# Mixture-of-experts scatter: five experts into zeroed planes summed on VectorE, three added to the output by DMA

**Profiler page.** How to read it: one execution, slowest core, us unless ns; L and a number is a source line. 1 busy time by engine, 2 the same in 40 slices (tenths; PEclk the granted TensorE clock), 3 DMA queues, 4 the chain that set the end, 5 groups by cost and what they waited for, 6 DMA issues and landing times. The chain is left out here.

```text
span 698.8 us, 7810 instructions
## 1 busy us (share of the span) xinstructions
PE 496.6 (71%) x1968; PEld 321.0 (46%) x1969; DVE 443.9 (64%) x1019; ACT 336.5 (48%) x678; POOL 305.0 (44%) x249
## 2 busy tenths in 40 slices
PE   6998887663455337576989985455997877987781
PEld 4765564431232222122357753344674654755660
DVE  0579999886999999999267764566444343343111
ACT  2889999864344323545399972320323222232130
POOL 4000000001565436785233321212587888888875
PEclk9999999776555557999999996557999999999896
DMA  6413442546503033453000007532133233333332
GB/s 208 124 36 110 136 134 79 191 88 139 218 3 117 11 139 122 143 216 128 2 0 1 1 0 259 110 104 75 34 43 46 42 43 48 39 47 44 39 39 26
DMA packets 46208, 59.16 MB, mean 85 GB/s; under 512 B 10678, under 2 KB 39020, under 8 KB 45404
## 3 DMA queue, kind: packets, MB, share of 16 engines
q1 hardware_dynamic: 27520, 39.72, 17.7%
q0 software_dynamic: 12976, 17.99, 13.2%
q10 hardware_dynamic: 5676, 1.03, 1.0%
HBM read 38.25 MB, written 20.47 MB: 84 GB/s over the span
## 5 line engine op out<-in xcount | busy, mean ns | idle before, releaser
L1738 POOL DMA_INDIRECT out<-xs,work x64 | 100.8, 1575 | 27.3 <-issue 18.9
L1815 ACT ACTIVATE xs<-psum,vec 128x512 f32<-128x512 f32 x64 | 44.0, 688 | 102.9 <-PE psum L1767 101.3
L1220 POOL TENSOR_TENSOR work<-dtx,work 128x544 f32<-128x544 f32 x16 | 20.2, 1267 | 154.4 <-DMA work<-bc_head 154.4
L1715 DVE TENSOR_SCALAR_CACHE_REDUCE work<-psum,first 128x272 f32<-128x272 f32 x64 | 31.9, 499 | 87.0 <-PE psum L1708 87.0
L1728 POOL DMA_INDIRECT work<-x_rows,work x64 | 62.1, 970 | 30.4 <-issue 16.4
L1777 PEld LDWEIGHTS psum<-dt,xs 128*128 128x128 f32 x512 | 68.5, 210 | 3.3 <-issue 0.5
L1777 PE MATMUL psum<-dt,xs 128*128 128x128 f32 x512 | 68.4, 292 | 0.1
L949 ACT ACTIVATE psum<-first,vec 128x544 f32<-128x544 f32 (+1 forms) x28 | 24.9, 889 | 83.0 <-DVE first L1079 83.0
L875 PE MATMUL psum<-work,ident 128*128 128x272 f32 x64 | 34.9, 701 | 41.6 <-POOL work L1241 41.6
L1767 PE MATMUL psum<-work,dt 128*128 128x512 f32 x128 | 59.8, 593 | 0.8 <-DVE work L1718 0.8
L1708 PE MATMUL psum<-first,work 128*128 128x273 f32 x128 | 41.9, 422 | 10.7 <-DVE work L1698 9.5
(11 more groups left out here) (234 smaller groups left out, 1131.8 us busy)
## 6 DMA issues: line engine op xcount, KB each, us to landing
first<-patches_in SPq DMA_DIRECT2D x16, 432.0 KB, 3.6
dt<-w_in SPq DMA_DIRECT2D x2, 2048.0 KB, 10.8
dt_tab<-dt SPq DMA_DIRECT2D x16, 255.0 KB, 3.4
dt_tab<-dtx SPq DMA_DIRECT2D x16, 255.0 KB, 4.0
work<-bc_tab SPq DMA_DIRECT2D x8, 510.0 KB, 6.6
h_save<-work SPq DMA_DIRECT2D x1, 2176.0 KB, 7.7
work<-bc_head SPq DMA_DIRECT2D x2, 1088.0 KB, 12.2
work<-h_save SPq DMA_DIRECT2D x1, 2176.0 KB, 8.5
```

The lines of the kernel that those rows point to most:

```text
L1738: pool.indirect_dma_start(out, bass.IndirectOffsetOnAxis(ap=idx[:, i:i + 1], axis=0), oute[u % 2][:, j, :], None, compute_op=ALU.add).then ...
L1815: nc.scalar.activation(hid[u % 2][:, f, :], bank[f][:, 0:UNIT], ACT.Gelu, bias=vec[:, V_B1 + u // 2 * FT + f:V_B1 + u // 2 * FT + f + 1]). ...
```

**Timings so far.**

| | before |
|---|---|
| median of 3 runs | 704.5 us (701.35 to 705.5) |
| profiled execution, its own time | 700.75 us |
| profiled execution, span | 698.8 us |
| busy in the span: PE, DVE, ACT, POOL | 496.6, 443.9, 336.5, 305.0 us |
| POOL indirect DMAs of the experts | 64 gathers, 62.1 us; 64 scatters, 100.8 us |
| expert units, from 540 to 565 us: PE busy, POOL busy | 20.82 of 25, 20.19 of 25 us |
| mean granted TensorE clock | 0.845 |

**Reference program.**

```python
def _L0_ffn_ref(x, Wr, W1, b1, W2, b2):
    E, F, CAP = (8, 512, 1024)
    ...
    x_flat = x.reshape(N, Dd)
    probs = jax.nn.softmax(x_flat @ Wr, axis=0)
    vals, idx = jax.lax.top_k(probs.T, C)
    selected = x_flat[idx]
    h = jax.nn.gelu(jnp.einsum('ecd,edf->ecf', selected, W1) + b1[:, None, :], approximate=False)
    out_e = jnp.einsum('ecf,efd->ecd', h, W2) + b2[:, None, :]
    weighted = vals[..., None] * out_e
    output = jnp.zeros_like(x_flat).at[idx.reshape(-1)].add(weighted.reshape(-1, Dd))
    return output.reshape(Bb, Tt, Dd)
...
h = concatenate([tokens(x), txt], axis=1)        # 16 x 272 rows of 128
h = h + block(_layernorm(h))
h = h + _L0_ffn_ref(_layernorm(h), ...)
```

**Modification.** The results of the first five experts (units 0 to 9) are written by indirect DMAs without addition into five planes in DRAM, one per expert, each of the output's size. SyncE fills the planes with zeros during the block stage. The residual h goes to a tensor of its own and is loaded into SBUF as a running total; after an expert's two units have landed its plane is loaded in two parts of 128x2176, and VectorE adds each part to the total. When the fifth plane is added, the total is stored to the output, and GpSimd waits for that store before the scatters of units 10 to 15, which add to the output as before. There are five gather buffers instead of three, four further result buffers for units 10 to 13, and five slot tiles beside each unit instead of four, so that all slots are found by unit 10. The gathers of units 12 to 14 stand behind the scatter of unit 9. The wait for all earlier scatters is gone for units 0 to 10. (Some semaphores of earlier stages are merged to make room; left out below.)

```diff
 AHEAD = 3
+SLOTS_BESIDE = 5
+NGATH = 5
...
+PLANES = 5
+PARTS = ((0, 17), (17, 34))
...
+    h_rows = nc.dram_tensor("h_rows", [B * T, P], F32, kind="Internal").ap()
+    planes = [nc.dram_tensor(f"plane{e}", [B * T, P], F32, kind="Internal").ap() for e in range(PLANES)]
...
+        zero_set, zeroed = sem("zero_set"), sem("zeroed")
+        zero_b = view(work, 10752, PARTS[0][1], P)
+
+        def part_of(rows, q):
+
+            lo, hi = PARTS[q]
+            return rows.rearrange("(p j) c -> p j c", p=P)[:, lo:hi, :]
+
+        def zero_sync(sp):
+            sp.wait_ge(zero_set, 1)
+            for plane in planes:
+                for q, (lo, hi) in enumerate(PARTS):
+                    sp.dma_start(part_of(plane, q), zero_b[:, 0:hi - lo, :]).then_inc(zeroed, 16)
...
+            nc.gpsimd.memset(zero_b, 0.0).then_inc(zero_set, 1)
...
-        gath = [m.take(TPU, ROW) for _ in range(3)]
+        gath = [m.take(TPU, ROW) for _ in range(3)] + [view(bigy, 6400 + i * TPU * ROW, TPU, ROW) for i in range(2)]
...
-        oute = [view(bigx, 2600 + (2 * FT + i) * UNIT, TPU, P) for i in range(2)]
+        oute = [view(bigx, 2600 + (2 * FT + i) * UNIT, TPU, P) for i in range(2)] + [
+            view(bigy, 4352 + i * UNIT, TPU, P) for i in range(4)]
+        total = view(work, 0, B * T // P, P)
+        plane_s = view(bigy, 0, B * T // P, P)
...
-        target = {"x": x_rows, "h": out}
+        target = {"x": x_rows, "h": h_rows}
...
-        gathered = [sem(f"gathered{i}") for i in range(3)]
+        gathered = [sem(f"gathered{i}") for i in range(NGATH)]
+        total_in, plane_added, base_out = sem("total_in"), sem("plane_added"), sem("base_out")
+        plane_in = [sem(f"plane_in{q}") for q in range(len(PARTS))]
+
+        def oute_of(u):
+
+            return oute[u % 2 if u < 2 * PLANES or u >= 2 * PLANES + 4 else 2 + u - 2 * PLANES]
+
+        def slots_beside(u):
+
+            first_slot = AHEAD * TPU + SLOTS_BESIDE * u
+            return [i for i in range(first_slot, first_slot + SLOTS_BESIDE) if i < TILES]
+
+        def planes_sync(sp):
+            sp.wait_ge(t_st["h"], 16 * NGA)
+            sp.dma_start(total, h_rows.rearrange("(p j) c -> p j c", p=P)).then_inc(total_in, 16)
+            for e in range(PLANES):
+                for i in range(2):
+                    sp.wait_ge(scattered[i], 16 * TPU * (e + 1))
+                for q, (lo, hi) in enumerate(PARTS):
+                    if e:
+                        sp.wait_ge(plane_added, len(PARTS) * (e - 1) + q + 1)
+                    sp.dma_start(plane_s[:, lo:hi, :], part_of(planes[e], q)).then_inc(plane_in[q], 16)
+            for q, (lo, hi) in enumerate(PARTS):
+                sp.wait_ge(plane_added, len(PARTS) * (PLANES - 1) + q + 1)
+                sp.dma_start(part_of(out, q), total[:, lo:hi, :]).then_inc(base_out, 16)
         scattered = [sem(f"scattered{i}") for i in range(2)]
...
         def moe_pool(pool):
             def gather(u):
-                if u >= 3:
-                    pool.wait_ge(M["scaled"], u - 2)
+                if u >= NGATH:
+                    pool.wait_ge(M["scaled"], u - NGATH + 1)
                 for j in range(TPU):
                     i = u * TPU + j
                     pool.wait_ge(C["idx"], i + 1)
-                    pool.indirect_dma_start(gath[u % 3][:, j, :], None, x_rows, bass.IndirectOffsetOnAxis(
-                        ap=idx[:, i:i + 1], axis=0)).then_inc(gathered[u % 3], 16)
+                    pool.indirect_dma_start(gath[u % NGATH][:, j, :], None, x_rows, bass.IndirectOffsetOnAxis(
+                        ap=idx[:, i:i + 1], axis=0)).then_inc(gathered[u % NGATH], 16)
 
             def scatter(u):
                 pool.wait_ge(M["scaled"], u + 1)
-                if u % 2 == 0 and u:
+                if u == 0:
+                    pool.wait_ge(zeroed, 16 * len(PARTS) * PLANES)
+                if u == 2 * PLANES:
+                    pool.wait_ge(base_out, 16 * len(PARTS))
+                if u % 2 == 0 and u > 2 * PLANES:
                     for i in range(2):
                         pool.wait_ge(scattered[i], 16 * TPU * (u // 2))
                 for j in range(TPU):
                     i = u * TPU + j
-                    pool.indirect_dma_start(out, bass.IndirectOffsetOnAxis(ap=idx[:, i:i + 1], axis=0),
-                                            oute[u % 2][:, j, :], None, compute_op=ALU.add).then_inc(
-                                                scattered[u % 2], 16)
+                    at = bass.IndirectOffsetOnAxis(ap=idx[:, i:i + 1], axis=0)
+                    if u < 2 * PLANES:
+                        ins = pool.indirect_dma_start(planes[u // 2], at, oute_of(u)[:, j, :], None)
+                    else:
+                        ins = pool.indirect_dma_start(out, at, oute_of(u)[:, j, :], None, compute_op=ALU.add)
+                    ins.then_inc(scattered[u % 2], 16)
             pool.wait_ge(probs_in, 16 * KB)
             pool.wait_ge(t_st["x"], 16 * NGA)
             pool.wait_ge(t_st["h"], 16 * NGA)
             gather(0)
             gather(1)
             for u in range(UNITS):
-                if u + 2 < UNITS:
+                if u < 2 * PLANES:
                     gather(u + 2)
+                if u == 2 * PLANES + 1:
+                    gather(UNITS - 1)
                 scatter(u)
+                if u == 2 * PLANES - 1:
+                    for ahead in range(u + 3, UNITS - 1):
+                        gather(ahead)
             for i in range(2):
                 pool.wait_ge(scattered[i], 16 * TPU * (UNITS // 2))
...
             def slot(u, j):
-                if u + AHEAD < UNITS:
-                    slot_pe(pe, (u + AHEAD) * TPU + j)
+                for i in slots_beside(u)[j:j + 1]:
+                    slot_pe(pe, i)
...
-                outputs(u, (0, 1))
+                outputs(u, (0,))
                 slot(u, 3)
-                outputs(u, (2, 3))
+                outputs(u, (1, 2))
+                slot(u, 4)
+                outputs(u, (3,))
...
                 dve.wait_ge(M["out"], u + 1)
-                if u >= 2:
+                if 2 <= u < 2 * PLANES:
                     dve.wait_ge(scattered[u % 2], 16 * TPU * (u // 2))
+                elif u >= 2 * PLANES + 4:
+                    dve.wait_ge(scattered[u % 2], 16 * TPU * PLANES)
+                to = oute_of(u)
                 nc.vector.tensor_tensor(
-                    oute[u % 2], bank[5 + u % 2][:, 0:UNIT].rearrange("p (j c) -> p j c", c=P),
+                    to, bank[5 + u % 2][:, 0:UNIT].rearrange("p (j c) -> p j c", c=P),
                     b2_s[:, u // 2:u // 2 + 1, :].to_broadcast([P, TPU, P]), ALU.add).then_inc(M["bias"], 1)
                 dve.wait_ge(M["bias"], u + 1)
-                dve.wait_ge(gathered[u % 3], 16 * TPU * (u // 3 + 1))
+                dve.wait_ge(gathered[u % NGATH], 16 * TPU * (u // NGATH + 1))
                 for j in range(TPU):
-                    ins = nc.vector.tensor_scalar(oute[u % 2][:, j, :], oute[u % 2][:, j, :],
-                                                  gath[u % 3][:, j, P + u // 2:P + u // 2 + 1], None, ALU.mult)
+                    ins = nc.vector.tensor_scalar(to[:, j, :], to[:, j, :],
+                                                  gath[u % NGATH][:, j, P + u // 2:P + u // 2 + 1], None, ALU.mult)
                 ins.then_inc(M["scaled"], 1)
             for u in range(AHEAD):
                 reach_dve(dve, u)
                 for j in range(TPU):
                     slot_dve(dve, u * TPU + j)
             dve.wait_ge(b2_in, 16)
+
+            def add_plane(e, q):
+
+                lo, hi = PARTS[q]
+                dve.wait_ge(plane_in[q], 16 * (e + 1))
+                if e:
+                    dve.wait_ge(plane_added, len(PARTS) * (e - 1) + q + 1)
+                else:
+                    dve.wait_ge(total_in, 16)
+                nc.vector.tensor_tensor(total[:, lo:hi, :], total[:, lo:hi, :], plane_s[:, lo:hi, :],
+                                        ALU.add).then_inc(plane_added, 1)
             for u in range(UNITS):
-                if u + AHEAD < UNITS:
-                    reach_dve(dve, u + AHEAD)
-                    for j in range(TPU):
-                        slot_dve(dve, (u + AHEAD) * TPU + j)
+                for i in slots_beside(u):
+                    if i % TPU == 0:
+                        reach_dve(dve, i // TPU)
+                    slot_dve(dve, i)
+                e = (u - 3) // 2
+                adding = u >= 3 and u % 2 and e < PLANES
+                if adding:
+                    add_plane(e, 0)
                 weigh(u)
+                if adding:
+                    add_plane(e, 1)
...
             scan_sync(sp)
-            sp.wait_ge(stage_done[2], 4)
+            zero_sync(sp)
+            sp.wait_ge(stage_done, 12)
             sp.dma_start(w1_s, w1).then_inc(w_in, 16)
             sp.dma_start(w2_s, w2).then_inc(w_in, 16)
             rows_sync(sp)
```

(46 more changed lines are left out.)

**Outcome.** New time over old: 1.0285, so slower.

The changed kernel takes 721.38 us (median of 4 runs, 717.56 to 723.81) against 702.92 us for the kernel before: a ratio of 1.0285, with a 95% interval of 1.0238 to 1.0333. It is 2.9% slower. The ratio isn't the quotient of the two medians, which is 1.0263; both lie inside the interval, and the ratios of the experiments are of the same kind. The profiled execution took 719.98 us, its span is 718.1 us.

What follows compares the result with a forecast made beforehand. It took GpSimd's descriptor making to bound the expert stage, at 12.65 us a unit. Saving 12 us over nine units and losing 5 in the tail gave -7 us, so 698 us, between 684 and 711.

Steps and rivals of the forecast that it cites:

- the kernel was bound by GpSimd's descriptor making: Expert stage, unit 0's scatter to unit 9's: GpSimd's four gathers and four scatters set 12.65 us a unit.
- a scatter without addition costs what a gather does: Units 0 to 9 on GpSimd: 1.27 us with idle instead of 1.575 plus 0.30, so 10.2 us a unit, 2.4 less.
- the limit passes to TensorE: Units 0 to 9: with GpSimd at 10.2 us a unit, TensorE sets the pace, 11.3 us a unit with additional costs.
- the 10.0 forecast: TensorE's own work in the expert stage: about 10.0 us a unit, given 2.62 us of waiting for gathered rows in 12.65.
- the plane additions hold VectorE back ... about 0.6 us a unit: Units 0 to 9: TensorE's next slot tile waits for some of a plane addition on VectorE, about 0.6 us a unit.
- The sum of 11.3 us a unit: Units 0 to 9: TensorE's work, fifth slot tile and waits for additions give 11.3 us; nine units save 12 us.
- The price of an addition, up to 2.9 us: VectorE's time for adding one plane part of 2176, taken from 692 ns for 512 elements: up to 2.9 us.
- the tail grows by 5 us: Unit 9's scatter to the end, 80.7 us before: -2.4 for cheap scatters, 5 lost waiting, 2.5 for bare landing waits.
- 25 us from unit 9's scatter to unit 10's: First adding scatter waits 25 us for the total; GpSimd has about 20 us to issue, so 5 us are lost.
- two more units on TensorE (18 us): Before the first adding scatter: TensorE's part of the 25 us wait, beside an addition (2.9) and half an 8.5 us transfer.
- two bare waits for landing scatters of 2.5 us each: Tail: with gathers already issued, two waits for landing scatters are bare instead of one, 2.5 us more.
- the forecast of -7 us: Whole kernel: -12 us in units 0 to 9 and +5 in the tail, zeroing costing nothing, so 698 us.

**Why the prediction was wrong.**

I forecast 698 us, faster; it is 721.4 us, 2.9% slower. The main cause is the ten additions on VectorE. With each of them cut to one row in 17 and all else kept, the changed kernel takes 701.6 us instead of 721.4, as long as the kernel before (0.9973, interval 0.9934 to 1.0011). The second cause is the turn from planes to adding: with the adding scatters freed from the wait for the stored total, the stretch in which it stands falls from 33.6 to 24.3 us in the profile, and the changed kernel takes 717.5 us.

**Right: the kernel was bound by GpSimd's descriptor making, and a scatter without addition costs what a gather does.** In the changed kernel an undisturbed one takes 0.97 us, with addition 1.57. With nothing but the addition left out for the first five experts, the kernel before takes 682.9 us instead of 703.1 (its median beside that run). The gain that the change went after is real, 20 us.

**Right: the limit passes to TensorE.** The kernel before with the addition left out needs 10.68 us a unit instead of 12.65; GpSimd's own work is 8 x 1.27 = 10.2 us, and TensorE no longer waits for gathered rows. The limit lies 0.7 us higher than the 10.0 forecast, which took one unit's wait of 2.62 us off 12.65; over the nine units of the kernel before such waits came to 13.3 us, 1.5 a unit.

**Wrong, the step that cost most: "the plane additions hold VectorE back ... about 0.6 us a unit".** The sum of 11.3 us a unit was 10.0 of TensorE's own work, 0.62 for the fifth slot tile and 0.6 for the additions (11.2, rounded up). Measured: 10.68 without planes; 11.37 with planes, the fifth slot tile and additions of almost no size (102.4 us for nine units), so 0.69 for these; 13.32 with the additions whole (119.9 us), so 1.95 for them. The price of an addition, up to 2.9 us, was fine: it takes 2.42 us. Its effect on TensorE was not. Two per plane stand whole in VectorE's order, one ahead of a unit's weighting and one behind it, and the next unit's slot search starts behind both. TensorE then waits up to 4.88 us in one piece, and after that its clock is granted at 0.76 to 0.89 of full speed on average over the next unit, when part of its matmuls take twice as long (3.62 us for a group of 1.88), at a granted clock of 0.50, the lower level of 1.2 GHz. Of the 17.5 us that the additions cost over the nine units, about 8 are more waiting (18.5 us against 10.3) and about 9 more busy time (101.4 us against 92.0). Without the long waits the clock was 1.00 through the whole stretch. With the additions of three planes cut into ten pieces a plane of 0.61 us, beside the slot tiles, the same work cost only 4.4 us (106.8 - 102.4) instead of 17.5, and the kernel took 711.3 us.

**Wrong in size: the tail grows by 5 us.** It grew by 12.7, from 80.7 to 93.4 us. I had 25 us from unit 9's scatter to unit 10's; it is 33.6. The step that failed is "two more units on TensorE (18 us)": unit 11 on TensorE stands behind the transposes of unit 12's rows, and the gather of those was put behind unit 9's scatter. TensorE waits 5.98 us for it and goes on at a lower clock (a mean of 0.61 over the next 5.8 us). Measured, the three parts of the 25 us, which were 18, 2.9 and 4.3, are 25.2 us until the last addition starts, 2.4 for the addition and 6.0 for its store. With this gather ahead of unit 8's scatter the stretch is 25.2 us and the kernel takes 716.5 us. The part behind it was as forecast, two bare waits for landing scatters of 2.5 us each; unit 10's scatter to the end takes 59.7 us.

**Not a cause of the whole: traffic.** With the planes' loads cut to one row in 17 the kernel takes 723.5 us, no less than with them whole, and with the additions cut instead all the bytes move in a stretch that is 17.5 us shorter. Traffic shows in one place for which TensorE waits, the gathers of unit 12's rows: they land 6.1 us behind their issue beside a plane's load and 3.4 us without it. Nothing came of that, since the plane's addition then came earlier and held up the last of these gathers on GpSimd (2.28 us instead of 0.95). Zeroing the planes costs little, if anything: from the block stage's first product on POOL to the first gather of the experts it took 131.1 to 132.6 us in the six profiles with zeroing, and 130.6 and 131.5 us in the two without.

The account, in profiled spans: 20 us that cheap scatters can bring, of which 11.4 us remain in the first stretch with the additions cut to one row in 17; 17.5 us given back there by the additions, and 12.7 us in the tail, 4.6 of them the additions' too. That is -11.4 + 17.5 + 12.7 = 18.8, and with 0.5 us of later start the 19.3 us measured. Against the forecast of -7 us that is 26 too much: 12 for the additions (1.95 instead of 0.6 in nine units), 6 for the 10.68 instead of 10.0, and 8 in the tail. No one of them alone turns the sign: with the additions as cheap as forecast the first stretch would have saved 6 us, and the tail would still have lost 8 (12.7 less the additions' 4.6). Even with additions that cost almost nothing the change would only break even, at 701.6 us.

**What to carry to other kernels.**

Work moved to an engine with idle time is priced by what waits behind it in that engine's order, not by its length or by the engine's busy share: ask which instruction of which other engine stands next, and cut the new work into pieces that fit between them (here 0.6 us beside each slot tile instead of 2.4 us at a stretch). An idle time in TensorE is to be counted once for itself and again for the matmuls at a lower clock that may follow (here about 8 us of the one and 9 of the other). Where a stage changes its way of writing results, follow the last item of the old way through every queue up to the first of the new; a gather put off to a later place may be on that path.

**What the runs showed of the hardware.**

**An addition on VectorE with both inputs in SBUF holds up GpSimd's indirect DMAs.** In the kernel after, each of the eight indirect DMAs on POOL that begin during a plane addition takes 2.13 to 3.16 us instead of some 0.97, and ends 0.8 to 0.9 us after the addition does, as if it had begun there. One that begins ahead of the addition, be it by 0.03 us, takes its usual 0.94 us. Timeline of the kernel after:

```profile
535.96 0.94 POOL L1780 DMA_INDIRECT work<-x_rows,work  x1 [0.30 <-issue]
535.99 2.43 DVE L1922 TENSOR_TENSOR work<-work,dtx 128x2176 f32<-128x2176 f32 x1
...
569.14 2.42 DVE L1922 TENSOR_TENSOR work<-work,dtx 128x2176 f32<-128x2176 f32 x1
...
569.50 2.93 POOL L1796 DMA_INDIRECT plane<-xs,work  x1 [0.97 <-DVE xs L1905]
```

A gather that begins during a VectorE addition with one input in PSUM isn't held up. The kernel before, with the addition left out of the scatters of ten units, shows twelve of them, 0.94 to 1.01 us each, such as this one, which ends 0.5 us after the addition:

```profile
547.58 0.69 DVE L1833 TENSOR_TENSOR xs<-psum,xn 128x512 f32<-128x512 f32 x1 [1.08 <-PE psum L1780]
547.80 0.95 POOL L1728 DMA_INDIRECT work<-x_rows,work  x1 [0.30 <-issue]
```

The Trainium skill, "SBUF — State Buffer", section "Who interferes with whom", says that a VectorE instruction with two SBUF inputs contends with a GpSimd instruction that reads SBUF. The trace agrees, 2.93 us against 0.98. While the planes are filled, six DMAs are held up, 12 us in all. POOL had time to spare for it: TensorE waited 1.0 us for gathered rows there and 17.5 us for VectorE's slot search. No run takes the hold-up away and leaves the additions where they are.

**An indirect DMA with addition costs GpSimd 0.6 us more than one without**, 1.57 against 0.98 us for 128 rows of 512 bytes, in one kernel that has 24 of the one and 40 of the other.
